# Two buffers for the cross probabilities, closer tiles in the first block, and another step order in a four-block cross-attention kernel

## The chip, the cores and the metric

The kernel runs on one core of one Trainium2 chip. The metric is the device time of one execution in microseconds (us). A difference is judged by runs of both kernels on the same chip.

## The reference, cut to what matters

Eight sequences of 256 tokens (2048 rows of 128 numbers) pass through four blocks, each attending to the same small context of 64 rows per sequence:

```python
x = L0(x, ctx, ...)   # 16 heads of 8 over 64 context rows, gate, layer norm, or x where the entropy is low
x = L1(x, ctx, ...)   # one head of 128, 64 context rows
def step(t, p):       # L2: six layers of this, heads = 16 x 64
    tn = _ln(t, norm_g, norm_b)
    t = _mha(tn, tn, skv, sq, sow, sob, tgt_mask) + t      # self attention, 256 x 256 a head
    tn = _ln(t, norm_g, norm_b)
    t = _mha(src, tn, ckv, cq, cow, cob, src_mask) + t     # cross attention over 64 context rows
    tn = _ln(t, pg, pb)
    return t + (relu(tn @ w1 + b1) @ w2 + b2)
x = L3(x, ctx, ...)   # one head, softmax over the queries, layer norm
```

## The kernel before, in words

The 2048 rows are four **groups** (g = 0 to 3) of four **tiles** of 128 rows. Layers are l = 0 to 5; l = -1 stands for the first block. Self attention of a layer and group is 16 **units** (u; a pair of heads for one of the group's two sequences), 384 units in all.

`schedule()` writes one list of steps, the plan. Each engine's program walks through the plan and issues its own part of each step, so that the plan fixes the order of work on every engine, and engines meet through semaphores alone. A step that has no part on an engine does not exist there.

The main loop of the plan takes two units at a time (k, k + 1). Its steps are: `sc` (scores, TensorE), `se` (mask, row maximum and copy out of PSUM, VectorE), `ex` (exponentials with sums, ScalarE), `nm` (reciprocal on VectorE, then two products on GpSimd that normalise), `tu` (transposes, TensorE), `te` (their copies out, ScalarE and VectorE), `va` and `vo` (times values, copy), `op` (output projection), and for units to come `qk` (queries and keys, TensorE), `qe` (the upper half of each number, ScalarE) and `ql` (the lower half, VectorE), and `v`. A product of numbers split so is three matmuls.

Everything else is a **background chain**: a generator that yields a list of steps at every **tick**. There are four ticks in a loop turn of two units. `cross(l, g, gap)` is the chain of a group behind its self attention: layer norm (`ln_a` to `ln_d`) with the folded context beside it (`cm`, into C_hi and C_lo), folded values (`vt`, into Vp), four tiles, a second layer norm, feed forward (`ff1`, `ff2`), and the next layer's layer norm or the last block (`lb_a` to `lb_h`, which ends with the store). It starts 16 units after its own units began and three more, so chains of neighbouring groups overlap. A tile is `cs` (scores on TensorE; for l >= 0 VectorE adds the mask and takes the maximum, twice each), `cd` (subtraction of the maximum, GpSimd, only for l >= 0; in the first block VectorE does it in `cs`), `ce` (exponential, ScalarE), `cn` (sum and reciprocal on VectorE, normalisation on GpSimd), `ct` (transposes on TensorE, copies to `cpt` on ScalarE) and `co` (times values on TensorE, add on VectorE). `gap` is the number of ticks from tile to tile, and `at` in `tiles()` says at which tick of a tile each step stands. The probabilities of a tile lie in one buffer, `cwork`; the last group of the last layer takes `cwork` and half of `pt` in turn, and the first block's groups 0 and 1 take three buffers (`cP_of`, `tile_before`). The last group runs when no units are left, its chain interleaved with that of group 2.

The first block (l = -1) for groups 0 and 1 stands ahead of the units in an order written by hand, one letter a step. Groups 2 and 3 are background chains beside the first units of layer 0; `first_and_second` is what follows their tiles (`h_a` to `h_d`, then the second block `q1_a` to `q1_h`). `self_mask` converts the masks (`sm_a` on GpSimd, `sm_b` on VectorE). PSUM banks are given out in turn (`Banks`), each waiting for the engine that read it last.

Of the kernel before, what the change touches and what calls it, by code (L numbers as in the profile page):

```python
# [166 lines left out]
def schedule():  # L167
# [2 lines left out]
    plan = []  # L170
    back = Background()
    ln, stat = Slots(2), Slots(3)

    def add(*step):
        plan.append(step)
# [30 lines left out]
    def first_and_second(g, j):  # L206
        while stat.full():
            yield []
        x, _ = stat.take()
        yield [("h_a", g, x, j)]  # L210
        yield [("h_b", g, x, j)]
        stat.done(x)
        yield [("h_c", g, x, j)]
        ln.done(j)
        yield [("h_d", g, j)]
        yield []
        for piece in "abcdefgh":
            yield [("q1_" + piece, g)]
        if g == NG - 1:
            yield [("ld_ff", 0)]  # L220
        yield from layer_norm(0, 0, g)
# [16 lines left out]

    def tiles(l, g, gap):

        at = dict(cs=0, cd=0, ce=1, cn=2, ct=5, co=7) if gap > 4 else dict(cs=0, cd=0, ce=1, cn=2, ct=4, co=5)
        hj = None
        for tick in range(gap * (GT - 1) + at["co"] + 1):
            steps = []
            for step in ("ct", "co", "cs", "cd", "ce", "cn"):
                i, rest = divmod(tick - at[step], gap)
                if rest == 0 and 0 <= i < GT:
                    if step == "cd" and l < 0:
                        continue
                    if step == "co" and l < 0:  # L250
                        if i == 0:
                            while ln.full():
                                yield steps
                                steps = []
                            hj = ln.take("dve_hd", g, 3)
                        steps.append(("co", l, g, i, *hj))
                    else:
                        steps.append((step, l, g, i))
            yield steps
        return hj  # L260

    def beside(one, other):

        one, other = iter(one), iter(other)
        while True:
            a, b = next(one, None), next(other, None)
            if a is None and b is None:
                return
            yield (a or []) + (b or [])

    def folded(l, g):
        for half in range(2):
            yield [("cm", l, g, half)]
            yield []

    def cross(l, g, gap):
        if l >= 0:
            yield from beside(layer_norm(l, 1, g), [[]] + list(folded(l, g)))
        else:
            yield [("ck", g)]  # L280
            yield []
        yield [("vt", l, g, 0)]
        yield []
        yield [("vt", l, g, 1)]
        hj = yield from tiles(l, g, gap)
        if l < 0:
            yield from first_and_second(g, hj[0])
            return
        j = yield from layer_norm(l, 2, g)
        yield from feed_forward(l, g, j)  # L290
        if l + 1 < NLAYER:
            yield from layer_norm(l + 1, 0, g)
        else:
            yield from last_block(g)

    def self_mask():
        for i in range(2, NT // 2):
            yield [("sm_a", i)]
            yield [("sm_b", i)]
            yield []  # L300

# [11 lines left out]
    def pieces(*chain):  # L313
        return iter([[piece] for piece in chain])

    def first_tiles(g, *j):

        def ended(i):
            yield [("ct", -1, g, i)]
            yield [("co", -1, g, i, *j)]  # L320

        for i in range(GT):
            yield [("cs", -1, g, i)]
            yield [("ce", -1, g, i)]
            if i:
                yield [("cn", -1, g, i - 1)]
            if i > 1:
                yield from ended(i - 2)
        yield [("cn", -1, g, GT - 1)]
        yield from ended(GT - 2)  # L330
        yield from ended(GT - 1)

    def joined(*chains):
        for chain in chains:
            yield from chain

    def gate_chain():
# [6 lines left out]
        yield [("og_g",)]  # L344
        yield [("og_m",)]

    j0, before0 = ln.take("dve_hd", 0, 3)
    j1, before1 = ln.take("dve_hd", 1, 3)
    head = dict(
# [4 lines left out]
        e=pieces(("ent",), ("eg_a",), ("eg_b",), ("eg_c",), ("eg_d",)),  # L354
        o=gate_chain(),
        t=first_tiles(0),
        g=joined(pieces(("cg", 0, j0)), (piece for piece in first_and_second(0, j0) if piece)),
        u=joined(pieces(("ck", 1), ("vt", -1, 1, 0), ("vt", -1, 1, 1)), first_tiles(1, j1, before1), first_and_second(1, j1)),
        s=pieces(("sw", 0, 0), ("sw", 0, 1), ("wv", 0, 0), ("wv", 0, 1)),
        m=pieces(("sm_a", 0), ("sm_b", 0), ("sm_a", 1), ("sm_b", 1)))  # L360
# [6 lines left out]
    def where(k):  # L367
        return k // 64, k // 16 % NG, k % 64

    def qk(pair, *parts):  # L370
        l, g, u = where(2 * pair)
        for part in parts:
            add(part, l, g, u // 2 % NHP)
# [7 lines left out]
    def beside_units(k):  # L381

        slot, s = k // 16, k % 16
        l, g, u = where(k)
        if s == 3 and slot:
            back.start(cross(*where(k - 16)[:2], 6 if slot < NLAYER * NG else 2))
        if k >= total:
            return
        if 3 <= s < 3 + 4:
# [14 lines left out]
        if g == 0:  # L404
            if s == 4 and l:
                add("ld_wo", l, 1)
            if s == (12 if l == 0 else 3):
                add("ld_cross", l)
            if s == (13 if l == 0 else 9):
                back.start(cross_weights(l))  # L410
            if s == 10 and l == 0:
                back.start(cross(-1, 3, 4))

    for k in range(0, total + 4, 2):
        more, some = k < total, 2 <= k < total + 2
# [7 lines left out]
        if k >= 4:  # L423
            add("va", *where(k - 4)[::2])
            add("vo", *where(k - 4)[::2])
        if k == 0:
            qk(1, "qk", "qe", "ql")
            for n in range(GT):
                v(0, 0, n)
            back.start(cross(-1, 2, 4))  # L430
            back.start(self_mask())
        tick()
        if more:
            add("nm", l, u)
        if some:
            add("tu", *where(k - 2)[::2])
            add("te", *where(k - 2)[::2])
        beside_units(k)
        if more:
# [2 lines left out]
        if some:  # L442
            add("tu", *where(k - 1)[::2])
            add("te", *where(k - 1)[::2])
        tick()
        if k >= 4:
            add("op", *where(k - 4)[::2])
        if k + 4 < total:
            qk(k // 2 + 2, "qk")
            qk(k // 2 + 2, "ql")  # L450
        if more:
            add("nm", l, u + 1)
        if k + 4 < total:
            qk(k // 2 + 2, "qe")
        beside_units(k + 1)
        tick()
# [17 lines left out]
def decoder_kernel(nc, A, out):  # L474
# [3 lines left out]
    with ExitStack() as ctx:  # L478
# [25 lines left out]
        ctx_m = sb("ctx_m", [128, CK])  # L504
        work = sb("work", [128, 4, 1024])
        pt = sb("pt", [128, 2, 1024])
        cwork = sb("cwork", [128, 1024])
        cpt = sb("cpt", [128, 1024])
        lnbuf = sb("lnbuf", [128, 2, 512])
        wq1 = sb("wq1", [128, 128])  # L510
# [79 lines left out]
            return NT * (l + 1) + GT * g + i  # L590

        def cP_of(l, g, i):
            if (l, g) in ((-1, 0), (-1, 1)):
                return (cwork[:, :], pt[:, 1, :], work[:, 3, :])[(GT * g + i) % 3]
            return pt[:, 1, :] if two_tiles(l, g) and i % 2 else cwork[:, :]

        def two_tiles(l, g):

            return (l, g) == (NLAYER - 1, NG - 1)

        def tile_before(X, l, g, i):

            if (l, g) in ((-1, 0), (-1, 1)):
                return X - 3
            return X - 2 if two_tiles(l, g) and i else X - 1

        def heads(x):
            return x.rearrange("p (h k) -> p h k", h=NH)
# [1342 lines left out]
```

## Time and profile before

| | before |
|---|---|
| median of 3 runs | 2673.2 us (2672.94 to 2674.19) |
| the profiled execution | 2673.76 us, span 2671.8 us |
| TensorE matmul busy | 2522.2 us (94%) |
| VectorE busy | 2200.9 us (82%) |
| ScalarE busy | 1918.6 us (72%) |
| GpSimd busy | 1503.3 us (56%) |
| mean granted TensorE clock | 0.981 of full |

Engines in the profile: PE is TensorE (PEld its weight loads), DVE VectorE, ACT ScalarE, POOL GpSimd, SP SyncE. L12 is line 12 of the kernel. A row of waits names the waiting instruction, then the one that released it. Idle time of an engine that sets nothing costs nothing.

### The profile page before, as it was taken

Reading aid. Unit: us, or ns where it says so; the run is one execution under the profiler, and the core shown is the slowest. Engines: PE = TensorE matmul, PEld = TensorE weight load, DVE = VectorE, ACT = ScalarE, POOL = GpSimd, SP = SyncE. Lnnn points to the kernel's source line nnn. Section 1 sums busy time; section 2 is a strip of 40 time slices with the busy share of each in tenths; the row PEclk is TensorE's granted clock in tenths of the full one; section 3 lists DMA queues with packets and bytes.
Section 4 is the critical chain, followed back from the end, with each engine's and each line's share of the span. In section 5 each row is a group of like instructions: output and inputs, shape, how many; then the busy total and the mean of one; then the engine's idle time right before and its main releaser. Section 6 shows DMA issues by size and latency. Waiting matters only on the chain.

```text
span 2671.8 us, 55351 instructions
## 1 busy us (share of the span) xinstructions
PE 2522.2 (94%) x20284; PEld 2027.1 (76%) x20284; DVE 2200.9 (82%) x6466; ACT 1918.6 (72%) x5162; POOL 1503.3 (56%) x1573
## 2 busy tenths in 40 slices
PE   7688899999999999999999999999999999999976
PEld 4477687787787787787787787778788778777754
DVE  6787787888888888888888888888888887888873
ACT  4466676877777777777787777787777877776742
POOL 4564555665555565565665565665565565564542
PEclk8899899999999999999999999999999999999987
DMA  3000000000000000000000000000000000000000
GB/s 107 4 13 25 1 26 1 9 26 9 10 18 1 12 23 9 10 18 1 13 22 9 10 18 1 13 22 9 10 18 1 13 22 17 11 1 5 1 5 8
DMA packets 20893, 37.32 MB, mean 14 GB/s; under 512 B 2257, under 2 KB 9297, under 8 KB 20625
## 3 DMA queue, kind: packets, MB, share of 16 engines
q1 hardware_dynamic: 20624, 33.79, 3.8%
q8 instruction: 163, 2.67, 0.4%
q14 instruction: 106, 0.86, 0.1%
HBM read 32.74 MB, written 1.05 MB: 13 GB/s over the span
## 4 chain that ended last, share of the span: by engine, by line
PE 61%; DVE 29%; POOL 5%; ACT 3%; issue 2%; DMA 0%; SPq 0%; POOLq 0%
PE ps L951 8%; PE ps L920 8%; DVE work L1551 8%; PE ps L932 8%; DVE lnbuf L1467 6%; PE ps L821 5%; PE ps L657 5%; PE ps L659 5%; PE ps L658 4%; PE ps L965 4%; PE ps L806 3%; PE ps L998 3%; PE ps L989 3%; DVE qk_lo L1530 2%; DVE C_lo L1364 2%; POOL work L1740 2%
## 5 line engine op out<-in xcount | busy, mean ns | idle before, releaser
L1740 POOL TENSOR_TENSOR work<-work,rden 128x512 f32<-128x512 f32 x768 | 784.4, 1043 | 290.8 <-DVE rden L1557 290.6
L1213 ACT ACTIVATE work<-work,nmx 128x256 f32<-128x256 f32 x1536 | 761.9, 500 | 145.9 <-DVE nmx L1551 145.4
L1551 DVE CUSTOM_DVE_ANT_0 work<-ps,maskb,rowscale 128x256 f32<-128x256 f32 x1536 | 634.7, 478 | 63.6 <-PE ps L920 62.8
L1676 POOL TENSOR_TENSOR cwork<-cwork,cmx 128x1024 f32<-128x1024 f32 x94 | 178.9, 1903 | 431.5 <-DVE cmx L1396 431.5
L932 PE MATMUL ps<-ident,work 128*128 128x128 f32 x3072 | 406.6, 277 | 4.8 <-DVE Vp L1378 3.0
L932 PEld LDWEIGHTS ps<-ident,work 128*128 128x128 f32 x3072 | 344.8, 141 | 85.2 <-issue 65.3
L951 PE MATMUL ps<-pt,V 128*64 128x256 f32 x3072 | 376.1, 387 | 1.2 <-DVE qk_lo L1530 1.0
L1681 POOL TENSOR_TENSOR cwork<-cwork,crec 128x1024 f32<-128x1024 f32 x105 | 199.9, 1904 | 228.9 <-DVE crec L1410 228.8
L1199 ACT CAST qk_hi<-ps 128x512 fp32r<-128x512 f32 x384 | 219.9, 590 | 146.3 <-PE ps L659 133.7
L1561 DVE COPY pt<-ps 128x512 f32<-128x512 f32 x384 | 257.4, 676 | 73.4 <-PE ps L932 67.1
L1213 ACT ACTIVATION_READ_ACCUMULATOR work<-work,nmx 128x1 f32 x1536 | 291.0, 189 | 0.0
L951 PEld LDWEIGHTS ps<-pt,V 128*64 128x64 f32 x3072 | 204.5, 137 | 111.5 <-issue 2.0
L1530 DVE TENSOR_TENSOR qk_lo<-ps,qk_hi 128x512 fp32r<-128x512 f32 x384 | 250.1, 678 | 29.9 <-ACT qk_hi L1199 29.8
L920 PE MATMUL ps<-qk_hi 64*128 64x256 f32 x1536 | 244.9, 310 | 13.3 <-DVE qk_lo L1530 8.8
L1219 ACT COPY pt<-ps 128x512 f32<-128x512 f32 x384 | 223.6, 582 | 45.9 <-PE ps L932 45.3
L821 PEld LDWEIGHTS ps<-Vp,cpt 128*128 128x128 f32 x1792 | 221.3, 196 | 13.3 <-issue 3.6
L821 PE MATMUL ps<-Vp,cpt 128*128 128x128 f32 x1792 | 224.9, 280 | 2.9 <-ACT cpt L1148 2.7
L920 PE MATMUL ps<-qk_lo,qk_hi 64*128 64x256 f32 x1536 | 221.5, 279 | 0.0
L920 PE MATMUL ps<-qk_hi,qk_lo 64*128 64x256 f32 x1536 | 221.0, 278 | 0.0
L965 PE MATMUL ps<-wo,oT 128*128 128x128 f32 x1536 | 206.2, 277 | 0.9 <-ACT oT L1223 0.9
L920 PEld LDWEIGHTS ps<-qk_hi 64*128 64x128 f32 x1536 | 149.9, 185 | 74.7 <-issue 54.9
L1467 DVE TENSOR_SCALAR lnbuf<-t,mv 128x128 f32<-128x128 f32 x288 | 179.5, 684 | 27.0 <-POOL mv L1694 27.0
(220 smaller groups left out, 5146.1 us busy)
## 6 DMA issues: line engine op xcount, KB each, us to landing
wo<-in_wo SPq DMA_DIRECT2D x12, 256.0 KB, 2.6
stage<-in_cqT SPq DMA_DIRECT2D x6, 512.0 KB, 3.2
stage<-in_co SPq DMA_DIRECT2D x6, 512.0 KB, 3.2
w<-in_w SPq DMA_DIRECT2D x12, 256.0 KB, 2.8
stage<-in_wv SPq DMA_DIRECT2D x5, 512.0 KB, 5.2
stage<-in_wq SPq DMA_DIRECT2D x10, 256.0 KB, 3.6
stage<-in_wk SPq DMA_DIRECT2D x10, 256.0 KB, 3.3
G<-in_mask SPq DMA_DIRECT2D x8, 256.0 KB, 3.2
```

What stands on the lines that cost most here:

```text
L821: m = pe.matmul(ps, cpt[:, 128 * hp:128 * hp + 128], Vp[:, i // 2, hp, :], start=hp == 0, stop=hp == NHP - 1)
L920: m = pe.matmul(pair[h][:, 256 * a:256 * a + 256], ql[p, hp % 2, 0, q], kl[p, hp % 2, 1, k], start=i == 0, stop=i == 2)
L932: m = pe.transpose(ps[:, 256 * kt + 128 * a:256 * kt + 128 * a + 128], P4[:, a, h, 128 * kt:128 * kt + 128], ident[:, :])
L951: m = pe.matmul(ps[64 * h:64 * h + 64, SEQ * b:SEQ * b + SEQ], V[:, 2 * b + kt, e], T[:, 512 * h + 256 * kt:512 * h + 256 * kt + 256], sta ...
L965: m = pe.matmul(ps[:, c], oT[:, c], wo[:, hp, :], start=hp == 0 and a == 0, stop=hp == NHP - 1 and a == GT - 1)
L1213: e = act.activation(P4[:, a, h, :], P4[:, a, h, :], ACT.Exp, bias=nmx[:, x, c:c + 1], scale=-1.0, accum_out=den[:, x, c:c + 1])
L1219: act.copy(T_of(l, u)[:, 0:512], banks.at("tu", l, u, 0)[:, :]).then_inc(up("act_tu", l, u), 1)
L1467: k = dve.tensor_scalar(lnbuf[:, j, 128 * c:128 * c + 128], t[:, GT * g + c, :], mv[:, x, c, 0:1], mv[:, x, c, 1:2], ALU.subtract, ALU.mult)
L1530: dve.tensor_tensor(qk_lo[:, hp % 2, i, :], ps[:, :], f(qk_hi[:, hp % 2, i, :]), ALU.subtract).then_inc(up("dve_qk", l, g, hp, i), 1)
L1551: k = dve.tensor_tensor_reduce(P4[:, a, h, :], ps[:, 256 * a:256 * a + 256], maskb[:, n, :], rowscale[:, n:n + 1], BIG, ALU.add, ALU.min, ...
L1561: dve.tensor_copy(T_of(l, u)[:, 512:1024], banks.at("tu", l, u, 1)[:, :]).then_inc(up("dve_tu", l, u), 1)
L1740: pool.tensor_tensor(P4[:, a, :, :], P4[:, a, :, :], r, ALU.mult).then_inc(up("pool_nm", l, u, a), 1)
```

## The change

- `cwork` has two buffers, taken in turn by all tiles; the first block's groups 0 and 1 and the last group of the last layer have three.
- In the tiles of layers 0 to 5 `ct` stands at tick 6 instead of 5 (or 4), one tick ahead of `co`, and at the tick at which the next tile's `cs` stands, just before it. In the first block `ct` stays at 4 and `co` goes from 5 to 6.
- The last group has an order of its own, `last_tiles`, with scores of a tile two ahead of its transposes.
- The first block's groups 2 and 3 have a gap of 3 ticks instead of 4, and group 3 starts at unit 9 instead of 10. What is shared between chains (C and Vp) is held by one and released at the last `cs` and the last `co`; a chain that wants it yields empty ticks until then.
- A tick more between `sm_a` and `sm_b`, and between `q1_f` and `q1_g`. The first cross weights' chain starts at unit 12 instead of 13, the chain of layer 0's group 0 at step 2 instead of 3.
- In the loop `tu` of the older unit is written ahead of `nm`, and `nm` of the second unit ahead of `op`, `qk` and `ql`.

```diff
-        for piece in "abcdefgh":
-            yield [("q1_" + piece, g)]
+        for piece in "abcdef gh":
+            yield [("q1_" + piece, g)] if piece != " " else []
...
-        at = dict(cs=0, cd=0, ce=1, cn=2, ct=5, co=7) if gap > 4 else dict(cs=0, cd=0, ce=1, cn=2, ct=4, co=5)
+        at = dict(cs=0, cd=0, ce=1, cn=2, ct=6, co=7) if l >= 0 else dict(cs=0, cd=0, ce=1, cn=2, ct=4, co=6)
...
             yield steps
+            held.difference_update({"cs": "C", "co": "Vp"}.get(step) for step, _, _, i, *_ in steps if i == GT - 1)
         return hj
+
+    def last_tiles():
+
+        l, g = NLAYER - 1, NG - 1
+        for i in range(GT + 2):
+            if i < GT:
+                yield [("cs", l, g, i), ("cd", l, g, i)]
+            if 1 <= i <= GT:
+                yield [("ce", l, g, i - 1), ("cn", l, g, i - 1)]
+            if i >= 2:
+                yield [("ct", l, g, i - 2)]
+                yield [("co", l, g, i - 2)]
...
+    def hold(what):
+        while what in held:
+            yield []
+        held.add(what)
+
     def folded(l, g):
+        yield from hold("C")
...
         if l >= 0:
-            yield from beside(layer_norm(l, 1, g), [[]] + list(folded(l, g)))
+            yield from beside(layer_norm(l, 1, g), joined([[]], folded(l, g)))
         else:
+            yield from hold("C")
             yield [("ck", g)]
             yield []
+        yield from hold("Vp")
         yield [("vt", l, g, 0)]
         yield []
         yield [("vt", l, g, 1)]
-        hj = yield from tiles(l, g, gap)
+        if (l, g) == (NLAYER - 1, NG - 1):
+            yield from last_tiles()
+        else:
+            hj = yield from tiles(l, g, gap)
...
             yield [("sm_a", i)]
+            yield []
             yield [("sm_b", i)]
...
-        if s == 3 and slot:
-            back.start(cross(*where(k - 16)[:2], 6 if slot < NLAYER * NG else 2))
+        if s == {1: 2, 2: 3}.get(slot, 3) and slot:
+            back.start(cross(*where(k - 16)[:2], 6 if slot == NLAYER * NG - 1 else 6))
...
-            if s == 10 and l == 0:
-                back.start(cross(-1, 3, 4))
+        if slot == 0 and s == 9:
+            back.start(cross(-1, 3, 3))
+        if slot == 12 // 16 and s == 12 % 16:
+            add("ld_cross", 0)
+            back.start(cross_weights(0))
...
         tick()
+        if some:
+            add("tu", *where(k - 2)[::2])
         if more:
             add("nm", l, u)
         if some:
-            add("tu", *where(k - 2)[::2])
             add("te", *where(k - 2)[::2])
...
         tick()
+        if more:
+            add("nm", l, u + 1)
         if k >= 4:
             add("op", *where(k - 4)[::2])
         if k + 4 < total:
             qk(k // 2 + 2, "qk")
             qk(k // 2 + 2, "ql")
-        if more:
-            add("nm", l, u + 1)
-        if k + 4 < total:
             qk(k // 2 + 2, "qe")
...
-        cwork = sb("cwork", [128, 1024])
+        cwork = sb("cwork", [128, 2, 1024])
...
+            if few_units(l, g):
+                x = (GT * g + i) % 3 if l < 0 else i % 3
+                return cwork[:, x, :] if x < 2 else pt[:, 1, :] if l < 0 else work[:, 0, :]
+            return cwork[:, i % 2, :]
+
+        def few_units(l, g):
+            return (l, g) in ((-1, 0), (-1, 1), (NLAYER - 1, NG - 1))
...
+            return X - 3 if few_units(l, g) and (l < 0 or i > 1) else X - 2
```

## Rows read from the trace of the kernel before

**Rows 1.** Stretches: length, then busy time (instructions) of each engine, clock, DMA

```profile
111.80:360.00 248.20, 215.50 (x1660) 173.72 (x1660) 205.29 (x586) 157.20 (x428) 133.80 (x138) 0.94 0.05 15
...
1500.00:1600.00 100.00, 98.23 (x803) 79.16 (x801) 85.91 (x259) 76.96 (x210) 56.82 (x60) 1.00 0.06 18
...
2593.40:2634.00 40.60, 32.15 (x178) 26.10 (x176) 20.63 (x36) 13.94 (x22) 15.09 (x8) 0.85 0.00 0
2634.00:2671.80 37.80, 15.77 (x74) 9.36 (x74) 13.68 (x52) 6.87 (x15) 4.80 (x16) 0.76 0.05 14
```

**Rows 2.** TensorE's waits from 350 to 2450 us: total, times, longest

```profile
PE ps L779 <- DVE Vp L1378: 19.8, 20, 1.0
PE ps L833 <- DVE lnbuf L1467: 7.3, 14, 0.5
...
PE ps L932 <- POOL work L1740: 0.4, 1, 0.4
```

**Rows 3.** The last group's tiles in order of time: start, us, instruction [idle before]

```profile
2599.11 0.69 DVE L1396 TENSOR_REDUCE cmx<-pt 128x8 f32<-128x512 f32 x1
...
2599.82 1.06 ACT L1143 ACTIVATE cwork<-cwork 128x1024 f32<-128x1024 f32 x1 [1.43 <-POOL cwork L1676]
...
2601.03 1.21 DVE L1408 TENSOR_REDUCE csum<-cwork 128x16 f32<-128x1024 f32 x1
...
2602.27 0.25 DVE L1410 RECIPROCAL crec<-csum 128x16 f32<-128x16 f32 x1
2603.05 1.90 POOL L1681 TENSOR_TENSOR cwork<-cwork,crec 128x1024 f32<-128x1024 f32 x1
...
2605.01 1.46 PE L806 MATMUL ps<-ident,cwork 128*128 128x128 f32 x8 [4.25 <-POOL cwork L1681]
...
2607.78 0.69 DVE L1394 TENSOR_TENSOR cwork<-ps,maskrow 128x512 f32<-128x512 f32 x1 [5.26 <-PE ps L659]
...
2634.02 0.29 DVE L1431 TENSOR_TENSOR t<-ps,t 128x128 f32<-128x128 f32 x1 [2.16 <-PE ps L821]
...
2639.62 1.11 DVE L1619 TENSOR_SCALAR lnbuf<-lnbuf,mv 128x128 f32<-128x128 f32 x4 [2.04 <-POOL mv L1694]
...
2642.51 1.24 PE L833 MATMUL ps<-ident,lnbuf 128*128 128x128 f32 x4 [7.87 <-DVE lnbuf L1467]
```

**Rows 4.** TensorE's waits from 108 to 360 us

```profile
PE ps L806 <- POOL cwork L1681: 9.1, 5, 2.9
PE ps L871 <- DVE hT L1516: 4.4, 1, 4.4
...
PE ps L932 <- DVE Vp L1378: 3.0, 1, 3.0
```

**Rows 5.** The chain that ended last, from 108 to 150 us: start, us, what

```profile
142.54 1.29 DVE qk_lo L1530 x2
144.00 2.04 POOL work L1740 x2
146.04 1.24 POOL t L1733
147.28 1.87 POOL cwork L1681
149.19 0.87 PE ps L806 x6
```

**Rows 6.** One tile's transposes, copies and output in the periodic part

```profile
1566.17 1.05 ACT L1148 COPY cpt<-ps 128x512 f32<-128x512 f32 x2
1567.11 0.59 ACT L1219 COPY pt<-ps 128x512 f32<-128x512 f32 x1
...
1563.77 1.04 PE L806 MATMUL ps<-ident,cwork 128*128 128x128 f32 x8
...
1569.18 1.95 PE L821 MATMUL ps<-Vp,cpt 128*128 128x128 f32 x16
```

**Rows 7.** VectorE's scaling of a layer norm beside GpSimd's products, and alone

```profile
1501.53 3.63 DVE L1467 TENSOR_SCALAR lnbuf<-t,mv 128x128 f32<-128x128 f32 x4
...
1502.79 2.04 POOL L1740 TENSOR_TENSOR work<-work,rden 128x512 f32<-128x512 f32 x2
...
1591.50 1.11 DVE L1467 TENSOR_SCALAR lnbuf<-t,mv 128x128 f32<-128x128 f32 x4 [1.02 <-POOL mv L1694]
```

More of the change, by code:

```diff
@@ L172, in schedule @@
     ln, stat = Slots(2), Slots(3)
+    held = set()
     def add(*step):
@@ L320, in ended @@
             yield [("co", -1, g, i, *j)]
+            if g and i == GT - 1:
+                held.clear()
         for i in range(GT):
@@ L345, in gate_chain @@
         yield [("og_m",)]
+    held.update(("C", "Vp"))
     j0, before0 = ln.take("dve_hd", 0, 3)
@@ L356, in schedule @@
         t=first_tiles(0),
-        g=joined(pieces(("cg", 0, j0)), (piece for piece in first_and_second(0, j0) if piece)),
+        g=joined(pieces(("cg", 0, j0)), filter(None, first_and_second(0, j0))),
         u=joined(pieces(("ck", 1), ("vt", -1, 1, 0), ("vt", -1, 1, 1)), first_tiles(1, j1, before1), first_and_second(1, j1)),
@@ L406, in beside_units @@
                 add("ld_wo", l, 1)
-            if s == (12 if l == 0 else 3):
+            if l and s == 3:
                 add("ld_cross", l)
-            if s == (13 if l == 0 else 9):
+            if l and s == 9:
                 back.start(cross_weights(l))
-            if s == 10 and l == 0:
-                back.start(cross(-1, 3, 4))
+        if slot == 0 and s == 9:
[3 more added lines that the diff above has]
+            back.start(cross_weights(0))
     for k in range(0, total + 4, 2):
@@ L426, in schedule @@
         if k == 0:
+            back.start(cross(-1, 2, 3))
+            back.start(self_mask())
             qk(1, "qk", "qe", "ql")
@@ L429, in schedule @@
                 v(0, 0, n)
-            back.start(cross(-1, 2, 4))
-            back.start(self_mask())
         tick()
+        if some:
+            add("tu", *where(k - 2)[::2])
         if more:
@@ L592, in cP_of @@
         def cP_of(l, g, i):
[L593 to L599, printed above, removed]
+            if few_units(l, g):
[4 more added lines that the diff above has]
+            return (l, g) in ((-1, 0), (-1, 1), (NLAYER - 1, NG - 1))
         def tile_before(X, l, g, i):
-            if (l, g) in ((-1, 0), (-1, 1)):
-                return X - 3
-            return X - 2 if two_tiles(l, g) and i else X - 1
+            return X - 3 if few_units(l, g) and (l < 0 or i > 1) else X - 2
         def heads(x):
```

## The prediction, made before the changed kernel was run

> **What bounds the kernel now.** I read the table of stretches first, then TensorE's waits, then the chain of work that ended last, and last the instructions in order of time at the places that the change touches. From 550 us on the kernel is periodic, and TensorE is full there: busy for 98.2 of the 100 us from 1500 to 1600, while VectorE has 85.9 and nothing else reaches 77 [rows 1]. What TensorE still waits for in the middle 2100 us is mostly two things, 20 waits of 1 us for the copies of Vp (the second half of vt) and 14 of 0.5 us for a normalised row before a layer-norm transpose [rows 2]. The idle TensorE time lies at the ends: 248.2 - 215.5 = 32.7 us from the first scores of self attention to 360 us, where the rest of the first block runs beside the first units, 40.6 - 32.2 = 8.5 us in the last group's four cross tiles, and 37.8 - 15.8 = 22 us in the chain after them [rows 1]. The tiles and the chain after them are serial: what is saved on their path comes off the time one for one. In the middle only work taken from TensorE's path, or one of its waits, counts.
>
> **The change part by part.** No instruction is added or removed: the same operations run, other buffers hold the cross probabilities, and the written order differs. So every term is a wait or an overlap.
>
> *Last group (last_tiles, three buffers).* Now tiles start two ticks apart in two buffers, and the transpose of a tile (ct) is queued on TensorE ahead of the scores of the tile two behind. The rows show the price: VectorE ends tile 0's sums at 2602.5, GpSimd normalises until 2605.0, TensorE waits 4.25 us for that, transposes, and only then makes tile 2's scores, so VectorE sits idle 5.26 us until 2607.78 [rows 3]. With the third buffer and the new order the scores of tile 2 (cs) precede that transpose: after the second pair of ff1, at about 2602.2, they are there when VectorE is free at 2602.5. A tile costs VectorE four passes of 0.69 us plus a sum of 1.21 and a reciprocal of 0.25, GpSimd twice 1.90, ScalarE 1.06 and two copies [rows 3]. Laid out in the new order: VectorE does tile 2 until 2605.3 and tile 1's sums until 2606.8; TensorE fills its wait with ff2 (3.6 us) until 2605.8, then ct of tile 0; the adding of ff2 and the last block's first step (lb_a) put co of tile 0 at 2608.3 to 2610.1 and the scores of tile 3 at 2611.5; VectorE has tile 3 done by 2613.7, GpSimd by 2615.6. Here the new order has a fault of its own: tile 2's exponential (ce) stands on ScalarE behind the last block's lb_b, so it runs at about 2613.3, though its input is ready at 2607.2. From it the sums end at 2615.9, tile 3's exponential waits for lb_c until 2617.2, its sums end at 2619.8, GpSimd at 2621.7, and the last output comes at about 2626 against 2634.0, 8 us earlier. What is late next is the layer norm behind it: before, TensorE waits 7.87 us for it, until 2642.51, with the store part of group 2 (lb_h, 2.5 us of VectorE from 2639.62) in between [rows 3]. In the new order lb_h comes ahead of the last add, which puts that add at about 2627.4, and statistics, Newton steps and the first row take 3.7 us more: TensorE starts at 2631.1 instead of 2642.5. The term is -11. Its bounds: -14 if ScalarE's steps fall better than I laid them, -6 if one more wait as long as the 5.26 us one arises. The chain after it keeps its instructions.
>
> *First block's tiles closer (gap 3, group 3 two ticks sooner), more room between sm_a and sm_b and in q1.* Five waits of TensorE for GpSimd's normalised tile make 9.1 us of the 32.7; a wait for the q1 chain is 4.4, and one for the copies of Vp 3.0, the latter where the end of group 3's first block and vt of layer 0 fall on the same ticks [rows 4]. Group 3's tiles end three ticks earlier now, so those two part. But ct stays two ticks behind cn for these groups (2 and 4 in both versions), VectorE is busy 205.3 of the 248.2 us [rows 1], and closer tiles load it more per unit. Work is moved, not removed. The mask steps cost nothing where they are put: the first of them is needed by unit 16, the last by group 3's units, and GpSimd and VectorE have them done by unit 12; ld_cross and the mask loads pass nothing new on SP's queue. ck of group 2 comes a tick later, behind the first reciprocal.
>
> *The reciprocal (nm of the second unit) ahead of the two lower halves (ql).* On VectorE it passes 2 x 0.69 us; it cannot stall ql, because qe, for which ql waits, stands behind the same exponentials on ScalarE. GpSimd starts 1.3 us sooner. At 142.54 this is on the path, as ql, the product, two more GpSimd steps and then ct follow each other [rows 5]: 1.3 us there. In the middle TensorE hardly waits for GpSimd [rows 2], so it is hidden behind TensorE's work. The swap of nm and tu changes no engine's order, as tu is on TensorE alone, and costs nothing. For the first block as a whole I take -8, a quarter of the 32.7 idle; the bounds are -18 (a bit over half; the middle's own rate would leave 4 of idle time) and +5 (one more wait like the 4.4).
>
> *Folded context (hold), s == 2 for slot 1.* In the middle no hold binds: cs of the group in front ends some five ticks before cm. In slot 1 cm comes two ticks sooner, while vt waits for the layer norm, which must wait for a row buffer as before. 0.
>
> *ct a tick later in all groups (5 to 6), two buffers.* Since ct of a tile still precedes cs of the next on TensorE, the second buffer removes no wait in the middle. Moving ct puts 0.87 us of transposes behind tu or behind the next scores, so VectorE and ScalarE get their input that much sooner; TensorE's sum stays. Of the 14 waits of 0.5 us some may go. I take -3 over the middle; bounds -20 (0.87 us in each of 23 groups, if a transposition falls into a time that TensorE spends waiting anyway) and +5 (0.2 us a group). The cover it needs: cpt must be copied before co. At 1563 the transpose ends at 1564.8, the copies run 1566.17 to 1567.22, co starts at 1569.18 [rows 6]. One tick later te (0.59) goes first and the copies end at about 1567.8, which leaves 1.4 us.
>
> Sum: -11 - 8 - 3 = -22 on a profiled execution of 2673.76 us (span 2671.8), or 2651.8; the median of the runs is 0.6 lower, so **2651 us**.
>
> **Rivals.** *Only the tail pays* (0.20): the first block is bound by VectorE, reordering gives it nothing, and the middle stands: 2673 - 11 = 2662, between 2657 and 2667. For it speaks VectorE's 83% there, against it the waits in [rows 4], which are no VectorE work.
>
> *The middle pays too* (0.14): a ct that leaves a full stretch of TensorE for one in which it waits saves up to 0.87 us a group, 23 x 0.87 = 20, with 19 of head and tail: 2673 - 39 = 2634. Against it: the chain of ct, context and copies in the units after it is then as late as before.
>
> *Nothing to measure* (0.08): the tail's 11 us shrinks to its bound of 6 and closer tiles cost 2 to 5: about 2671.
>
> *Slower* (0.06): the later ct makes co wait for cpt in the middle. From 0.27 us a tile (24 of gain and threshold over 88 tiles) the gain is gone and the 0.2% passed; at the 0.57 us of one late copy it is 50 us, 2673 - 19 + 50 = 2704. Against it are the 1.4 us of room.
>
> *Slower through GpSimd* (0.02): four scalings of VectorE that take 1.11 us alone take 3.63 when GpSimd's products run beside them, 2.5 more [rows 7]; if the product moved forward met one such step in each of 22 groups, that is 55 us on VectorE, of which TensorE's cover hides a part unknown; with half of it 2673 - 19 + 27 = 2681. Against it: the scaling of [rows 7] meets the product of the first unit, which does not move, and the other stands ahead of the moved reciprocal on VectorE itself. The Trainium skill (SBUF — State Buffer, "Who interferes with whom") states as a rule that VectorE in its two-port mode and GpSimd exclude each other on a shared pair of ports for a whole instruction, and that the one issued first wins. The trace agrees where the two meet (3.63 against 1.11 us); by the rule any GpSimd product that slides onto such a scaling costs as much.
>
> **How the numbers follow.** My forecast (2640 to 2658) has 0.50, the rivals 0.20, 0.14, 0.08, 0.06 and 0.02. The range reaches over tail-only and part of the middle case: 2636 to 2667. A measurement of this kernel tells about 0.2%, 5.3 us, from no change: faster 0.84, same 0.08, slower 0.08.
>
> **What would show it.** In the profile after: the 5.26 us of idle VectorE before the third tile gone, and four tiles in some 32 us instead of 40.6; the wait before the layer-norm transpose near 5 us instead of 7.87; the idle time of TensorE from the first unit to 360 us near 25; the five waits for cwork shorter, not absent; a period in the middle within 0.3 us of now. It would be wrong if co shows waits for cpt in the periodic part, if VectorE's stretch in the first 250 us grows beyond 90%, or if the period itself moves by over 0.5 us.

## The result, and the profile after

The median went from 2673.3 us (2672.9 to 2674.2) to 2636.6 us (2635.4 to 2638.0, 4 runs): ratio 0.986, 95% interval 0.9849 to 0.9872. That is faster, as forecast, but by 36.7 us where the forecast had 22: below the 2640 to 2658 us that it gave its own case, and just inside the low edge of the whole range, 2636 to 2667. The profiled execution took 2637.99 us with a span of 2635.2.

First the stretches of the kernel after, with the columns of [rows 1]: length, busy time of TensorE, its weight loads, VectorE, ScalarE and GpSimd, then the granted clock (1.00 is TensorE's level of 2.4 GHz, 0.50 that of 1.2). They are the start beside the first units, the periodic part, the last group's four tiles, and the chain behind them:

```profile
111.50:345.00 233.50, 212.57 (x1657) 169.34 (x1658) 205.69 (x586) 155.25 (x428) 138.31 (x139) 0.96 0.06 19
1500.00:1600.00 100.00, 98.74 (x821) 80.09 (x820) 86.35 (x261) 77.22 (x209) 58.30 (x61) 1.00 0.06 18
2568.30:2600.00 31.70, 28.05 (x184) 22.75 (x182) 23.49 (x50) 14.11 (x24) 16.15 (x13) 0.98 0.00 1
2600.00:2635.20 35.20, 15.75 (x69) 9.10 (x67) 10.88 (x39) 6.37 (x13) 3.29 (x11) 0.74 0.05 15
```

To compare two kernels stretch by stretch one needs marks that exist in both. I take ScalarE's copy of a unit pair's output to oT; "unit 64" is the time of that copy for unit 64 of the program (the first unit of layer 1). The expectations below were written with marks up to 0.4 us off these (569.9 for after, and so 16.7 for the start's gain).

| stretch | before | after | difference | forecast |
|---|---|---|---|---|
| to unit 64 | 586.6 | 570.2 | -16.4 | -8 |
| unit 64 to 352 (18 groups) | 1794.2 | 1785.9 | -8.2 | -3, with the groups left out here |
| unit 352 to the last group's tiles | 212.7 | 212.2 | -0.5 | |
| the last group's four tiles | 40.6 | 31.7 | -8.9 | -8 |
| the chain behind them | 37.8 | 35.2 | -2.6 | -3 |
| span | 2671.8 | 2635.2 | -36.6 | -22 |

The end is the forecast's; the start gave twice its term and the middle more than twice.

**The end.** The tiles of the last group in the kernel after, TensorE's rows, then VectorE's, then the layer norm behind them (start, us, instruction, idle time before it):

```profile
2576.47 3.74 PE L1029 MATMUL ps<-w,hT 128*128 128x128 f32 x32
2580.04 1.04 PE L837 MATMUL ps<-ident,cwork 128*128 128x128 f32 x8
...
2576.94 0.25 DVE L1441 RECIPROCAL crec<-csum 128x16 f32<-128x16 f32 x1
2577.11 0.63 DVE L1425 TENSOR_TENSOR work<-ps,maskrow 128x512 f32<-128x512 f32 x1
...
2601.57 0.28 DVE L1462 TENSOR_TENSOR t<-ps,t 128x128 f32<-128x128 f32 x1
...
2605.62 1.24 PE L864 MATMUL ps<-ident,lnbuf 128*128 128x128 f32 x4 [5.36 <-DVE lnbuf L1498]
```

VectorE goes from tile 0's reciprocal straight to tile 2, where it had sat idle 5.26 us; TensorE's wait of 4.25 us is filled by ff2; and the wait before the layer-norm transpose is 5.36 us instead of 7.87 [rows 3]. Nearly half of the tiles' gain is the clock: it was granted at 0.85 on average over these tiles [rows 1] and is at 0.98 now, and TensorE is busy 28.05 us instead of 32.15 with about as many instructions.

**The start.** Cut into slots of 16 units (from unit 0 to 16, and 16 to 32), the kernel after reads

```profile
148.42:271.62 123.20, 115.37 (x948) 92.69 (x945) 109.67 (x303) 80.86 (x220) 72.28 (x68) 1.00 0.06 18
271.62:369.96 98.34, 94.45 (x772) 76.21 (x770) 85.20 (x265) 72.68 (x205) 61.13 (x64) 0.98 0.06 18
```

(these windows begin 0.3 us ahead of the copies, which changes no length), and the same two slots of before

```profile
148.48:274.01 125.53, 111.94 (x913) 91.54 (x913) 104.73 (x296) 80.33 (x216) 66.82 (x66) 0.97 0.05 16
274.01:385.22 111.21, 99.72 (x790) 81.30 (x787) 89.78 (x271) 75.41 (x211) 63.24 (x65) 0.94 0.05 16
```

The second slot, where group 3's first block overlaps with the first decoder group, holds 12.9 of the 16.4 us. From unit 0 to 64 TensorE is idle 18.0 us instead of 31.8, and busy 403.5 instead of 406.3: waits make 13.8 us of the gain, and at most 2.8 are the clock (0.98 on average before, 1.00 now). Up to unit 32 (148.42 to 369.96 us) these are its longest waits in after (total, times, longest):

```profile
PE ps L873 <- DVE t L1524: 1.8, 1, 1.8
PE ps L951 <- DVE qk_lo L1561: 1.5, 2, 1.0
PE ps L837 <- POOL cwork L1712: 1.5, 2, 1.0
```

The 9.1 us for the normalised tile, 4.4 for the q1 chain and 3.0 for Vp of [rows 4] are gone or small.

**The middle.** From unit 64 to 352 TensorE's busy time is that of before (first row before, then after):

```profile
586.55:2380.70 1794.15, 1765.26 (x14650) 1433.90 (x14652) 1525.09 (x4573) 1383.91 (x3771) 1052.72 (x1104) 1.00 0.04 12
...
569.87:2355.80 1785.93, 1765.19 (x14652) 1430.96 (x14648) 1525.79 (x4573) 1390.02 (x3771) 1051.59 (x1105) 1.00 0.04 12
```

All 8.2 us are idle time, and the waits name it, in before and then in after:

```profile
PE ps L779 <- DVE Vp L1378: 17.9, 18, 1.0
PE ps L833 <- DVE lnbuf L1467: 6.8, 13, 0.5
PE ps L920 <- DVE qk_lo L1530: 3.1, 18, 0.2
```

```profile
PE ps L810 <- DVE Vp L1409: 8.2, 18, 0.7
PE ps L864 <- DVE lnbuf L1498: 6.8, 13, 0.5
PE ps L951 <- DVE qk_lo L1561: 4.2, 18, 0.2
```

The wait of the second half of vt for the copies of Vp, once a group, fell by 9.7 us in these 18 groups; the wait of the scores for the lower halves (ql, into qk_lo) grew by 1.1. The 0.5 us waits before the layer-norm transposes, of which the forecast hoped for some, are all still there.

### The profile page after: what moved, and what is told of

It is laid out like the page before. It is cut to its first block, busy times and chain, and to the rows that moved or that the text cites. A ratio compares the mean times of both kernels' runs of the same rounds, so it can differ in the third digit from the quotient of the medians.

```text
span 2635.2 us, 55307 instructions
## 1 busy us (share of the span) xinstructions
PE 2513.2 (95%) x20284; PEld 2012.7 (76%) x20284; DVE 2202.2 (84%) x6466; ACT 1923.3 (73%) x5162; POOL 1503.4 (57%) x1573
## 4 chain that ended last, share of the span: by engine, by line
PE 70%; DVE 22%; ACT 3%; POOL 3%; issue 2%; DMA 0%; SPq 0%; POOLq 0%
PE ps L982 10%; PE ps L963 10%; PE ps L951 9%; PE ps L852 6%; PE ps L688 5%; PE ps L690 5%; PE ps L689 5%; DVE lnbuf L1498 5%; PE ps L996 5%; DVE work L1582 4%; PE ps L837 3%; PE ps L1029 3%; PE ps L1020 3%; DVE qk_lo L1561 2%; DVE pt L1592 2%
## 5 line engine op out<-in xcount | busy, mean ns | idle before, releaser
L1582 DVE CUSTOM_DVE_ANT_0 work<-ps,maskb,rowscale 128x256 f32<-128x256 f32 x1536 | 635.2, 480 | 37.5 <-PE ps L951 36.7
L1712 POOL TENSOR_TENSOR cwork<-cwork,crec 128x1024 f32<-128x1024 f32 x109 | 207.5, 1904 | 247.0 <-DVE crec L1441 246.9
L996 PEld LDWEIGHTS ps<-wo,oT 128*128 128x128 f32 x1536 | 190.9, 192 | 10.3 <-issue 1.9
```

The source lines that it names most:

```text
L996: m = pe.matmul(ps[:, c], oT[:, c], wo[:, hp, :], start=hp == 0 and a == 0, stop=hp == NHP - 1 and a == GT - 1)
L1582: k = dve.tensor_tensor_reduce(P4[:, a, h, :], ps[:, 256 * a:256 * a + 256], maskb[:, n, :], rowscale[:, n:n + 1], BIG, ALU.add, ALU.min, ...
```

## The experiments

Each kernel is after or before with one part undone or done. Before was run beside them and had medians of 2673.8 to 2674.4 us, so their times can be set against 2636.6 and 2673.9. Beside after itself it had 2673.3, so that up to 1.1 us of a difference to 2636.6 can be the chip's.

### Which part pays where: e1 to e4

e1, the layout of the first block's late tiles as before, in after (cut):

```
-        ... else dict(cs=0, cd=0, ce=1, cn=2, ct=4, co=6)
+        ... else dict(cs=0, cd=0, ce=1, cn=2, ct=4, co=5)
...
-        if s == {1: 2, 2: 3}.get(slot, 3) and slot:
+        if s == 3 and slot:
...
-        if slot == 0 and s == 9:
-            back.start(cross(-1, 3, 3))
+        if slot == 0 and s == 10:
+            back.start(cross(-1, 3, 4))
...
+        if slot == 0 and s == 13:
             back.start(cross_weights(0))
...
-            back.start(cross(-1, 2, 3))
-            back.start(self_mask())
             qk(1, "qk", "qe", "ql")
...
+            back.start(cross(-1, 2, 4))
+            back.start(self_mask())
```

The last part puts the starts of group 2's chain and of the masks behind the first query passes again.

> The kernel after, with the first block's late tiles laid out as before: gap 4 instead of 3, co 5 ticks behind cs, group 3 started at s == 10, its weights at s == 12 and 13, the first folded group at s == 3. Everything else as after. Theory A (the parts add up, each in its own stretch): the start gave back 16.7 us up to unit 64 although the sum said 8, and nearly all of it hangs on these places: 2636.6 + 13 to 17 = 2650 to 2654 us; units 16 to 32 take about 111 us again instead of 98.3, and the middle from unit 64 to 352 stays at 1785.9 us. Rival B (two buffers and the earlier reciprocal carry the start, the spacing little): 2637 to 2642 us, units 16 to 32 at 98 to 101 us.

2668.3 us (2666.5 to 2675.4 in 10 runs), 31.7 over after: far more than the whole gain at the start. Undone with the rest in place, these parts make the start worse than before's: in the profiled run unit 64 came at 606.9 us, and that run was one of the long ones (2675.1), so some 600 in a usual one by estimate (606.9 less the 6.8 us over the median). Neither expectation held; the parts at the start do not add up.

e2, the last group by the old step order (`tiles` with gap 2, ct at 4, co at 5), three buffers kept:

> The kernel after, with the last group's tiles in the old order of steps (gap 2, ct at 4, co at 5), but with its three buffers. Theory A (the order made the gain at the end, 12 to 13.5 us from the last group's V' on): 2636.6 + 9 to 13 = 2646 to 2650 us. Rival B (the third buffer took the wait of the third tile away whatever the order): 2636.6 + 0 to 5 us, and the 5.26 us of idle VectorE ahead of the third tile stay away.

2648.9 us, +12.2: Theory A. The third buffer alone leaves the stall where it was, VectorE idle 5.06 us (e2's line numbers are 3 lower), and the clock too: from 2569 to 2610 us, its tiles, it was granted at 0.85 on average, with TensorE busy 32.56 us.

```profile
2578.14 0.25 DVE L1438 RECIPROCAL crec<-csum 128x16 f32<-128x16 f32 x1
2583.46 0.69 DVE L1422 TENSOR_TENSOR work<-ps,maskrow 128x512 f32<-128x512 f32 x1 [5.06 <-PE ps L687]
...
2618.46 1.25 PE L861 MATMUL ps<-ident,lnbuf 128*128 128x128 f32 x4 [7.88 <-DVE lnbuf L1495]
```

e3, ct of the decoder groups at tick 5 and the second reciprocal behind the query passes:

> The kernel after, with the cross transposes (ct) at tick 5 again and the second reciprocal of a turn behind the query passes again, both throughout; buffers, hold and the rest as after. Theory A (these two make the middle shorter, by 0.46 us a group, together 8.2 us from unit 64 to 352): 1794 us there again, and 2636.6 + 8 to 14 = 2645 to 2651 us in all. Rival B (the second buffer of cross probabilities makes it): 1786 us there as after, and 2636 to 2640 us in all.

2647.1 us, +10.4; unit 64 to 352 takes 1794.1 us, as in before, and unit 64 comes at 571.7, 1.5 us later than in after. Theory A: the two are the middle, and little of the start.

e4, all orders of before, only buffers and hold of after:

> The order of before in every place, with only the buffers of after (two for the cross probabilities, three for the last group) and the hold ahead of the folded context. Theory A (buffers enable, the order pays): 2673 us within 0.2%, so 2668 to 2678. Rival B (the buffers free VectorE from waiting for the copies and pay by themselves): 2655 to 2665 us.

2674.0 us, ratio 1.0001 (0.9992 to 1.001). The buffers pay nothing by themselves.

### Which of the two ticks: e5 and e6

```
-        at = dict(cs=0, cd=0, ce=1, cn=2, ct=6, co=7) if l >= 0 else ...
+        at = dict(cs=0, cd=0, ce=1, cn=2, ct=5, co=7) if l >= 0 else ...
```

> The kernel after with the cross transposes (ct) of the decoder groups at tick 5 again instead of 6, nothing else. With both ticks back the run was 10.4 us longer than after, all of it 0.48 us a group. Theory A (ct a tick later makes it, as the forecast had it): 2645 to 2648 us, 1794 us from unit 64 to 352. Rival B (the second reciprocal of the turn, issued ahead of op and the query passes, makes it): 2636 to 2639 us, 1786 us from unit 64 to 352.

> The kernel after with the second reciprocal and negated maximum of each turn behind the query passes again, nothing else. Theory A (the forecast: hidden in the middle, at most 1.3 us at the start): 2636 to 2639 us, 1786 us from unit 64 to 352. Rival B (this makes the middle's gain): 2645 to 2648 us and 1794 us there. Between the two, if each gives a part: 2639 to 2645.

e5: 2647.7 us, +11.1, and 1796.2 us from unit 64 to 352: Theory A. e6: 2640.4 us (2637.0 to 2641.5), +3.8, between its two theories, and 1785.3 us there, so not in the middle. In its profiled run 1.3 us of the difference are there at unit 64 (571.5), and its span is 2637.3, 2.1 over after's; of the rest of the 3.8 up to 1.1 can be the chip's, and where the others lie is open. TensorE's waits in e5 and in e6 over these units, one kernel each:

```profile
PE ps L810 <- DVE Vp L1409: 17.8, 18, 1.0
PE ps L864 <- DVE lnbuf L1498: 6.8, 13, 0.5
PE ps L951 <- DVE qk_lo L1561: 5.1, 24, 0.2
```

```profile
PE ps L811 <- DVE Vp L1410: 9.5, 18, 0.7
PE ps L865 <- DVE lnbuf L1499: 6.8, 13, 0.5
PE ps L952 <- DVE qk_lo L1562: 3.1, 18, 0.2
```

So ct alone makes the middle's gain. The earlier reciprocal gives nothing there and is not free: it delays the lower halves. With ct at 5 it makes these units 2.1 us longer (1796.2 in e5, 1794.1 in e3) and takes the waits for qk_lo from 3.1 to 5.1 us; with ct at 6 it adds 1.1 us of them (e6 to after) and takes 1.3 from the waits for Vp.

How ct does it: with ct at 5 the transposes of a group's last tile (0.87 us of TensorE by the forecast) stand ahead of the last scores of a slot; with ct at 6 they stand behind these scores, at the start of the next turn, and still ahead of vt. TensorE's order in before (e5's is the same), then in after:

```profile
683.96 1.04 PE L806 MATMUL ps<-ident,cwork 128*128 128x128 f32 x8
684.93 0.39 PE L920 MATMUL ps<-qk_hi 64*128 64x256 f32 x2
```

```profile
667.89 0.39 PE L951 MATMUL ps<-qk_hi 64*128 64x256 f32 x2
...
671.39 1.09 PE L837 MATMUL ps<-ident,cwork 128*128 128x128 f32 x8
```

The other engines get the scores that much sooner, and TensorE does the transposes in time in which it would wait for the copies of Vp. The last turn of a slot and the first of the next, in e5 and then in after:

```profile
662.34:671.59 9.25, 9.25 (x83) 7.70 (x81) 8.33 (x28) 8.32 (x25) 5.90 (x5) 1.00 0.01 2
671.59:685.99 14.40, 14.40 (x136) 12.13 (x135) 12.12 (x47) 10.19 (x31) 7.38 (x15) 1.00 0.00 1
```

```profile
662.84:671.20 8.36, 8.36 (x77) 6.75 (x73) 8.21 (x28) 7.32 (x23) 5.83 (x5) 1.00 0.01 2
671.20:685.81 14.61, 14.61 (x138) 12.10 (x135) 12.35 (x47) 11.39 (x33) 7.43 (x16) 1.00 0.01 2
```

The turn that ct left is 0.89 us shorter, the one it entered only 0.21 longer by ScalarE's marks, and the next, which holds vt's wait, lasts 12.9 us in both: TensorE comes later to vt and waits 0.4 us there instead of 1.0. The other transposes of a group gained nothing: only one more pair of turns changes by over 0.1 us from before to after, one from 11.41 to 10.75 and the next from 11.90 to 12.69. VectorE's side at the same place in after:

```profile
688.50 3.19 DVE L1498 TENSOR_SCALAR lnbuf<-t,mv 128x128 f32<-128x128 f32 x4
691.62 1.40 DVE L1409 COPY Vp<-ps 64x512 f32<-64x512 f32 x2
```

The scaling ahead of the Vp copy takes 3.19 us instead of 3.63, but in before, e5 and after alike it ends 0.3 to 0.4 us behind the end of GpSimd's product (in after 691.69 and 691.36). So the wait that is left seems to hang on GpSimd; no run moved that product to show it. The 3.19 us, against 1.11 alone [rows 7], agree with the Trainium skill (SBUF — State Buffer, "Who interferes with whom"), by which VectorE in its two-port mode and GpSimd exclude each other on a shared pair of ports for a whole instruction.

### How the start hangs together: e7 to e11, e13 to e16

e7 keeps gap 3 in after but puts the starts back (group 3 at s == 10, weights at s == 13, group 2 and the masks behind the first query passes, s == 3). e8 is before with after's buffers, and gap 3 and co at 6 alone.

> The kernel after, with gap 3 and co at 6 kept in the first block's late tiles, but the starts as before: group 3 at s == 10, the cross weights at s == 13, group 2 behind the first query passes, the first folded group at s == 3. Undoing spacing and starts together cost 31.7 us. Theory A (the spacing carries it, since the score tile of i + 1 then stands ahead of the transpose of i on TensorE): 2636.6 + 0 to 5 us. Rival B (what counts is when the chain starts, not its spacing): 2636.6 + 10 to 25 us.

> The order of before with the buffers of after, and only the spacing of the first block's late tiles changed: gap 3 and co at 6. Theory A (the spacing alone takes away the waits of the transposes for the cross probabilities, 8 to 10 us of them up to unit 16): 2673.9 - 9 to 17 = 2657 to 2665 us. Rival B (the spacing pays only together with the earlier starts and the pauses between the mask steps): 2668 to 2674 us.

e7: 2645.2 us, +8.6, between its two theories. e8: 2681.7 us, ratio 1.0033 (1.0019 to 1.0048): the spacing alone makes the kernel slower. Both theories fell. The waits that Theory A wanted away did shrink, from 9.9 us in e4 to 3.5 (the normalised tile, from unit 0 to 400 us), but waits for other steps of VectorE grew in their place: 5.8 us for the q1 chain (1.6 in e4), 3.7 for the first block's t (2.0) and 2.4 for Vp.

e9 and e10 take pauses out of after:

```
     def self_mask():
             yield [("sm_a", i)]
-            yield []                    (e9 only)
-        for piece in "abcdef gh":       (e9 and e10)
+        for piece in "abcdefgh":
```

> The kernel after without its two kinds of pause: the mask steps again one tick behind each other (three ticks a pair instead of four), and no empty tick ahead of q1_g; spacing 3 and the early starts stay. Up to unit 64 the runs so far took 569.9 us (after), 576.7 (starts back), 585.3 (order of before), 594.9 (order of before with gap 3 alone) and 607.0 (gap 4 with the pauses). Theory A (the pauses and the gap go together, gap 3 pays only with them): 2636.6 + 8 to 18 us. Rival B (the pauses are worth nothing by themselves, as the forecast had it): 2636.6 within 2 us.

> The kernel after with only the empty tick ahead of q1_g taken out; the mask steps keep their pauses. Theory A (if the pauses pay at all, it is the mask steps', whose GpSimd instruction takes 1.9 us and sits between a turn's normalisations): 2636.6 within 3 us. Rival B (the empty tick lets the copy ahead of q1_g finish, and TensorE does not wait for it): 2636.6 + 3 to 10 us.

> The kernel after with gap 4, co at 5 and the starts of before in the first block, and the pauses out as well: the start is that of before, and only the ticks of the decoder groups and the last group's order are new. With the pauses in, this took 2668.3 us. Theory A (gap 4 and the pauses fall into step, every fourth tick, and hurt each other): 2673.9 - 8.5 for the middle - 12 for the end = 2652 to 2656 us. Rival B (the pauses do nothing, the loss at gap 4 came from the other parts): 2666 to 2670 us.

e9: 2643.9 (+7.3), just under Theory A's range and no match for B. e10: 2645.6 (+9.0), Theory B by its size: the q1 pause pays. With it out, the mask pauses give nothing: e9, which lacks them too, is 1.7 us shorter. No run takes them out with the q1 pause in. e11 (e1 without the pauses): 2657.0, 1 us over Theory A's range, 11.3 under e1. With gap 4 and the starts of before the pauses cost 11 us, in after's layout they gain 7 to 9.

> The kernel after with only the start of the first folded group (slot 1) at s == 3 again. Theory A (each part only shifts how the chains stand against one another; near the layout of after most shifts cost): 2636.6 + 2 to 8 us. Rival B (the forecast: nothing, since the layer norm holds vt up anyway): 2636.6 within 2 us.

> The order of before with the buffers of after (2673.96 us) and only the empty tick ahead of q1_g added. Taken out of after it cost 9.0 us. Theory A (a part has no worth of its own, only in its layout): anything between 2668 and 2682, most likely within 4 us of 2674. Rival B (the empty tick takes a wait away wherever it stands): 2663 to 2667 us.

> The kernel after with two empty ticks ahead of q1_g instead of one. Theory A (the layout of after is a narrow place): 2636.6 + 3 to 12 us. Rival B (more room is as good or better): 2632 to 2638 us.

> The kernel after with the empty tick ahead of q1_f instead of ahead of q1_g: only the transposes and the copy of q1_f stand a tick later. Theory A (what counts is how the chain behind stands, which is the same): 2636.6 within 2 us. Rival B (what counts is that q1_g doesn't wait for the copy of q1_f on ScalarE): 2636.6 + 4 to 9 us.

e13: 2637.8 (+1.2, not to be told from nothing). e14: 2689.6, ratio 1.0054 (1.0039 to 1.0069): the pause that is worth 9 us in after costs 15.6 in before's order, outside both ranges and with the sign against Theory B. e15 (`"abcdef  gh"`): 2640.0 (+3.4), Theory A by its lower end, though its profiled run is level with after at unit 64 (570.0). e16 (`"abcde fgh"`): 2647.7 (+11.1), 2 us over Theory B's range and far from A.

In e16 the matmuls of q1_g come one tick behind q1_f and wait for ScalarE's copy; in after, two ticks behind, they don't (e16, then after):

```profile
250.86 1.45 PE L911 MATMUL ps<-w,hT 128*128 128x128 f32 x8 [3.59 <-ACT hT L1225]
```

```profile
246.80 1.06 PE L911 MATMUL ps<-w,hT 128*128 128x128 f32 x8
```

There are two such waits, 6.3 us of the 11.1. That is the reason Theory B of e10 gave, but e10's own trace does not bear it out: there q1_g also comes one tick behind q1_f, and it does not wait for the copy at all. Its longest waits between 148 and 400 us are others:

```profile
PE ps L688 <- DVE nmx L1582: 4.2, 1, 4.2
PE ps L902 <- DVE hT L1547: 3.1, 2, 2.7
```

Nor does it lose time in the first slot, which is 121.6 us long (123.2 in after): 4.5 us come in the second, and 6.8 from unit 32 to 64, behind the first block, where TensorE is busy 198.4 us instead of 193.7 in stretches with the clock at 0.88 to 0.95. So in after the pause seems to matter by where it puts the chains behind it; that is argued, not shown.

In e14 the pause, put into the order of before, lengthens the waits for the normalised tile between 148 and 400 us from 9.9 us in 5 (e4) to

```profile
PE ps L835 <- POOL cwork L1710: 14.0, 7, 4.1
```

That is 4.1 of the 15.6 us. From unit 0 to 64 TensorE is idle 40.8 us instead of e4's 31.0 and busy 413.0 instead of 406.0; the rest is spread over many waits.

Unit 64 over the layouts: after 570.2, e9 575.8, e7 576.7, e10 579.4, e16 580.2, e4 585.6, before 586.6, e11 590.2, e8 594.9, e14 602.7, e1 606.9. Where it is late TensorE idles more, and the clock is granted lower too: in e1 at 0.96 on average from unit 0 to 64, TensorE idle 42.0 us and busy 414.8, against 1.00, 18.0 and 403.5 in after.

### Is there more at the end: e12, e17, e18

e12 holds group 2's last block back (lb_b to lb_e behind group 3's tiles, lb_f to lb_h behind ln_d of group 3), e17 only lb_f to lb_h; e18 is e17 with the later group's steps first in each tick.

```
     def last_block(g):
+        yield from after_last(g, "tiles")       (e12 only)
         yield [("lb_b", g)]
         ...
         yield [("lb_e", g)]
+        yield from after_last(g, "normed")
```

> The kernel after with group 2's last block moved in the tail: its query, scores and output steps behind group 3's last tile, its layer norm and store behind group 3's layer norm. In after some 3 us of TensorE work for it and 2.5 us of VectorE work of its layer norm stand ahead of the last tile's sum and of group 3's layer norm. Theory A (what is in front of the last group on its engines sets the end): 2636.6 - 3 to 6 = 2631 to 2634 us. Rival B (the layer norm of group 3 is a chain of small steps over four engines, and group 2's steps now stand between them): 2636.6 + 0 to 3 us.

> The kernel after with only group 2's last layer norm and its store (lb_f to lb_h) behind group 3's layer-norm transposes; its query, scores and output steps stay. Theory A (2.5 us of VectorE work stood ahead of the last tile's sum, 1.7 us of it waited for): 2636.6 - 1.5 to 3 = 2633.5 to 2635 us. Rival B (the small steps of the layer norm set the end whatever stands ahead): 2636.6 within 1 us.

> As e17, and from the last unit on each tick's steps of the later group ahead of the earlier group's, so that the exponentials and transposes of group 3's tiles stand ahead of group 2's last block. Theory A (the wait on ScalarE and VectorE behind lb_b and lb_d is on the path of the last two tiles): 1 to 3 us under e17, 2631 to 2634 us. Rival B (the tiles of group 3 are bound by GpSimd's 1.9 us products and TensorE's copies, and group 2's feed-forward is only delayed): as e17 or up to 3 us over it.

e12: 2637.8 us, Theory B. e17: 2635.9 (2634.0 to 2637.0), Theory B. e18: 2642.6, over both of its ranges. In e12 the last block's output step stands on TensorE ahead of the layer-norm transposes and waits for VectorE, which takes a scaling of the layer norm first:

```profile
2608.05 1.23 PE L1084 MATMUL ps<-hT 64*128 64x128 f32 x8 [4.04 <-DVE hT L1639]
2609.21 1.11 PE L873 MATMUL ps<-ident,lnbuf 128*128 128x128 f32 x4
```

e17 can't be told from after. e18 is 6 us worse. It writes tile 2's exponential ahead of lb_b, as the forecast had called for, but on ScalarE it now comes behind lb_a's copy, and it runs 20.0 us behind the first scores where after has 18.8: it came no sooner. Further on the output step waits 3.7 us for VectorE, the clock stands at 0.50 behind that wait (2600 to 2604 us), and co takes 3.78 us instead of 1.95. So e18 does not show what an earlier exponential is worth. None beats after by more than the runs scatter.

## Why the prediction was right and wrong

The step that failed most is the term of the start, "a quarter of the 32.7 idle": -8 forecast, -16.4 measured, 8.4 of the 14.7 us that the sum missed. The term of the middle was mis-sized as well, -3 against -8.2.

- *The end, -11:* the layout held, each step within some 1.5 us counted from the first scores, and so did the sum, -11.5. Tiles 31.7 us (forecast "some 32"), the wait behind them 5.36 (forecast near 5). e2 shows that the order makes it and not the third buffer. But the forecast argued from waits alone, and these gave only 4.8 of the tiles' 8.9 us. Its layout took co at 1.8 us and set its end against a time measured with the clock at 0.85, so that the clock's 4 us were in the 8 without being seen. The "fault" it named is there: tile 2's exponential starts at 2587.08, right behind lb_b at 2586.50, over 5 us after its input is ready (2581.76). What mending it would bring stays open, as e18 does not bring it forward.
- *Buffers and hold, 0; s == 2, 0:* right (e4, e13).
- *The reciprocal, hidden in the middle and 1.3 us at the start:* the 1.3 is in keeping with e6 (1.3 at unit 64), though e6's median says up to 3.8. In the middle it is nothing in the sum (1785.3 against 1785.9 us), but "it cannot stall ql" missed that it delays ql: with ct at 5 that costs 2.1 us (e5 against e3).
- *ct a tick later, -3 for the middle:* it measured -8.2 over 18 groups, and -10.2 against e5; over the whole kernel e5 says 11. "Of the 14 waits of 0.5 us some may go": none went. The 20 waits for Vp shrank, which the prediction had listed first and then not weighed against this edit. Its upper bound held the right mechanism ("if a transposition falls into a time that TensorE spends waiting anyway"): true for one tile of four, and 0.6 of the 0.87 us. The period moved by 0.44 us (98.78 to 98.34), outside the 0.3 that the prediction expected.
- *The start, -8:* it was a share and not a layout. The pause in q1, named in the heading of that part, got no price, which put it at nothing without a reason; it is worth 9 us in after (e10). That group 3's tiles end three ticks earlier was taken for a gain by itself, where the spacing alone costs 8 us (e8). The parts of the start have no worth of their own: the spacing costs 8 us alone and saves 23 beside the pauses and ticks of after (2668.3 in e1 against 2645.2 in e7), and the q1 pause costs 15.6 alone and saves 9.0 in after. Why exactly this combination is the good one is not shown; that stays open.
- *Rivals:* "the middle pays too" (2634, 0.14) came nearest in time, but by luck: the middle paid half of the 20 us it supposed, and the start made up the rest. That co would wait for cpt, and that the product would slide onto VectorE's scaling, did not happen.

## What to carry to other kernels

In the middle a mere reordering paid where the moved instruction entered a stretch in which its engine waits anyway: look along the whole path from its old place to its new one for such a wait, and price it there. Where several chains are woven by hand beside a full engine, the order is one choice and not a sum of parts; lay out the whole order, as for the end here, or give the term a range as wide as all the idle time, and try the parts together and not one after another. The buffers by themselves were worth nothing here (e4, e2) until the order used them.

## What the runs showed of the hardware

Idle TensorE time was followed by lower granted clock, in the same stretch. In before's last tiles TensorE waited 4.25 us until 2605.0 and 3.34 us until 2623.9, and the clock stood at 0.50 from 2606 to 2608 us and from 2624 to 2628. One co there took 3.79 us, and 1.95 where the clock was at 1.00:

```profile
2612.49 1.95 PE L821 MATMUL ps<-Vp,cpt 128*128 128x128 f32 x16
...
2623.89 1.97 PE L806 MATMUL ps<-ident,cwork 128*128 128x128 f32 x8 [3.34 <-POOL cwork L1681]
2625.68 3.79 PE L821 MATMUL ps<-Vp,cpt 128*128 128x128 f32 x16
```

The whole stretch went from 8.5 us idle and a clock of 0.85 [rows 1] to 3.7 us idle and 0.98, which took 4.1 us off TensorE's busy time for nearly the same instructions; e2, with the old order, is back at 0.85. So of the 8.9 us that this stretch gave, the removed waits are 4.8 and the clock about 4.
